# The wq loads on ScalarE's queue, and a last row tile whose residual, mean and product are formed elsewhere

**Profile.** One profiled execution on the slowest core, in us unless ns is written; L12 is line 12 of the kernel. 1 busy time (PEld: TensorE's weight loads), 2 busy tenths in 40 slices (PEclk: granted clock), 3 DMA queues, 4 the chain that ended last, 5 costly groups with the idle time before them and its releaser, 6 DMA issues.

```text
span 150.1 us, 2143 instructions; the slowest of 8 cores (149.0 to 150.1 us)
## 1 busy us (share of the span) xinstructions
PE 141.9 (95%) x650; PEld 117.1 (78%) x650; DVE 97.6 (65%) x158; ACT 59.3 (40%) x97; POOL 18.6 (12%) x40
## 2 busy tenths in 40 slices
PE   6989999999999999999999999999999999999940
PEld 6958788888888887888888888888888888888820
DVE  0455766999856996977779779885437427535441
ACT  3163828499645370152631437852220220220000
POOL 1000000000000003030200300000041341342511
PEclk9999999999999999999999999999999999999998
DMA  4999981005300000350532604600003322431111
GB/s 135 171 256 240 252 283 66 2 2 154 130 0 0 0 0 0 98 181 7 149 131 57 217 10 161 119 0 2 0 0 85 129 70 72 140 72 70 70 70 70
DMA packets 6443, 13.77 MB, mean 92 GB/s; under 512 B 672, under 2 KB 928, under 8 KB 6432
## 3 DMA queue, kind: packets, MB, share of 16 engines
q1 hardware_dynamic: 6288, 13.50, 30.8%
q10 hardware_dynamic: 144, 0.13, 0.3%
HBM read 11.53 MB, written 2.10 MB: 91 GB/s over the span
## 4 chain that ended last, share of the span: by engine, by line
PE 89%; DMA 4%; DVE 2%; ACT 1%; issue 1%; SPq 1%; POOLq 0%; DVEq 0%; ACTq 0%
PE ps L263 28%; PE ps L264 28%; PE ps L265 28%; DMA probs<-wk_t 4%; PE ps L291 1%; PE ps L295 1%; PE ps L299 1%; PE ps L306 1%; PE ps L318 1%; PE ps L313 1%; DVE stats L740 0%; DVE xt_raw L737 0%; ACT b_hi L527 0%; ACT b_hi L524 0%; POOLq L36 0%
## 5 line engine op out<-in xcount | busy, mean ns | idle before, releaser
L263 PE MATMUL ps<-b_hi 128*128 128x512 f32 x64 | 24.9, 389 | 0.0
L264 PE MATMUL ps<-b_lo,b_hi 128*128 128x512 f32 x64 | 24.9, 389 | 0.0
L265 PE MATMUL ps<-b_hi,b_lo 128*128 128x512 f32 x64 | 24.9, 389 | 0.0
L710 DVE TENSOR_TENSOR b_lo<-probs,b_hi 128x1024 fp32r<-128x1024 f32 x8 | 9.9, 1237 | 16.8 <-ACT b_hi L515 16.8
L515 ACT CAST b_hi<-probs 128x1024 fp32r<-128x1024 f32 x8 | 8.4, 1049 | 25.8 <-PE ps L265 25.8
L877 POOL TENSOR_TENSOR probs<-xt_raw,probs 128x512 f32<-128x512 f32 x4 | 5.2, 1298 | 78.4 <-ACT probs L488 78.4
L263 PEld LDWEIGHTS ps<-b_hi 128*128 128x128 f32 x64 | 12.0, 188 | 2.5
L265 PEld LDWEIGHTS ps<-b_hi,b_lo 128*128 128x128 f32 x64 | 12.0, 188 | 2.5
L264 PEld LDWEIGHTS ps<-b_lo,b_hi 128*128 128x128 f32 x64 | 12.0, 188 | 2.5
L263 PE MATMUL ps<-b_hi,s_hi 128*128 128x512 f32 x32 | 12.6, 393 | 0.0
L263 PE MATMUL ps<-xt_hi,a_hi 128*128 128x512 f32 x32 | 12.5, 391 | 0.0
(11 more groups left out here) (83 smaller groups left out, 252.7 us busy)
## 6 DMA issues: line engine op xcount, KB each, us to landing
xt_raw<-adj_t SPq DMA_DIRECT2D x8, 512.0 KB, 3.6
xt_raw<-x_t SPq DMA_DIRECT2D x8, 256.0 KB, 13.1
xt_raw<-x SPq DMA_DIRECT2D x8, 256.0 KB, 2.9
out<-xt_raw SPq DMA_DIRECT2D x8, 256.0 KB, 2.0
probs<-wk_t SPq DMA_DIRECT2D x4, 256.0 KB, 6.7
probs<-w SPq DMA_DIRECT2D x1, 1024.0 KB, 15.2
probs<-wq_t SPq DMA_DIRECT2D x3, 256.0 KB, 7.3
probs<-wq_t ACTq DMA_DIRECT2D x1, 128.0 KB, 3.3
```

Of the source, the lines that this page charges most:

```text
L263: pe.matmul(dst, left[0], right[0], start=first, stop=False, skip_group_check=onto)
L264: pe.matmul(dst, left[0], right[1], start=False, stop=False, skip_group_check=onto)
L265: return pe.matmul(dst, left[1], right[0], start=False, stop=last, skip_group_check=onto)
L710: nc.vector.tensor_tensor(p_lo[:, n % 2, :, :], probs[:, :, tile(n)], p_hi[:, n % 2, :, :].bitcast(F32), ALU.subtract).then_inc(p_split, 1)
```

**Old kernel.**

| | before |
|---|---|
| time, median of 2 runs | 151.74 us (151.45 to 152.03) |
| the profiled execution's own time | 151.6 us |
| its span, slowest core (all cores 149.0 to 150.1) | 150.1 us |
| PE busy | 141.9 us (95%) |
| DVE, ACT, POOL busy | 97.6, 59.3, 18.6 us |
| share of the chain that ended last: PE | 89% |
| the same: DMA, DVE, ACT | 4%, 2%, 1% |

**Computes.**

```python
# per graph: x [1024, 512] f32, adj [1024, 1024] int32; W, wq, wk [512, 512] f32
output = x @ W
q, k = x @ wq, x @ wk
alpha = jnp.maximum(q @ k.T, 0.0) * (adj != 0)
alpha = jax.nn.softmax(alpha, axis=0)      # axis=1 of the batched array
y = x + alpha @ output
m = jnp.mean(y, axis=-1, keepdims=True)
v = jnp.var(y, axis=-1, keepdims=True)
result = (y - m) / jnp.sqrt(v + 1e-5)
```

**Modification.** The three full wq tiles and the second half of wq's first tile are issued by ScalarE's queue, ahead of its first activation, instead of by SyncE's queue between the wk tiles. The last row tile gets its residual from TensorE: x is split into hi and lo, and two matmuls by an identity open the accumulation of the last product. Its statistics are read from PSUM; VectorE subtracts the mean from PSUM in an instruction of its own, and the product with the inverse deviation is cut into a left half on VectorE and a right half on ScalarE. GpSimd makes the diagonal at the start, ScalarE rounds it. The hunks that only declare names are left out (`left` and `right` are the two halves of the 512 columns, `x_hi` and `x_lo` lie in `xt_hi` and `xt_lo`, free by then).

```diff
@@ -97,6 +97,8 @@
         eps = sb("eps", [P, 1], F32)
         minus_half = sb("minus_half", [P, 1], F32)
         primer = sb("primer", [P, 1], F32)
+        diagonal = sb("diagonal", [P, P], F32)
+        identity = sb("identity", [P, P], F32R)
         ps = ctx.enter_context(nc.psum_tensor("ps", [P, 8, BANK], F32))
         a_ps = [ps[:, t, :] for t in range(KT)]
@@ -218,10 +232,6 @@
             for k in range(KT):
                 sp.dma_start(wqk_raw[:, 2 * k + 1, :], wk_t[tile(k), :]).then_inc(wk_loaded[k], DMA)
-                if k == 0:
-                    sp.dma_start(wqk_raw[:, 0, D // 2:], wq_t[tile(0), D // 2:]).then_inc(wq0_loaded[1], DMA)
-                else:
-                    sp.dma_start(wqk_raw[:, 2 * k, :], wq_t[tile(k), :]).then_inc(wq_loaded[k], DMA)
             for h in range(NH):
                 for k in range(KT):
                     sp.dma_start(xt_raw[:, k, half(h)], x_t[tile(k), half(h)]).then_inc(xt_loaded[h * KT + k], DMA)
@@ -246,7 +256,8 @@
                 if n < MT - 1:
                     sp.wait_ge(normed, n + 1)
                 else:
-                    sp.wait_ge(last_normed, 1)
+                    sp.wait_ge(left_normed, 1)
+                    sp.wait_ge(right_normed, 1)
                 sp.dma_start(out[tile(n), :], rows[:, n % XS, :]).then_inc(rows_stored[n % XS], DMA)
                 if n + XS < MT:
@@ -421,12 +432,19 @@
                 if n >= MIX:
                     pe.wait_ge(summed, n - MIX + 1)
+                if n == MT - 1:
+                    pe.wait_ge(identity_made, 1)
+                    pe.wait_ge(x_hi_done, 1)
+                    pe.matmul(mix_ps[n], identity[:, :], x_hi, start=True, stop=False)
+                    pe.wait_ge(x_split, 1)
+                    pe.matmul(mix_ps[n], identity[:, :], x_lo, start=False, stop=False)
                 for m in range(MT):
                     if n == 0:
                         pe.wait_ge(v_split, m + 1)
                     mm = passes(mix_ps[n], (p_hi[:, n % 2, m, :], p_lo[:, n % 2, m, :]),
-                                (v_hi[:, m, :], v_lo[:, m, :]), m == 0, m == MT - 1)
+                                (v_hi[:, m, :], v_lo[:, m, :]), m == 0 and n < MT - 1, m == MT - 1)
                 mm.then_inc(mixed, 1)
         @block.scalar
@@ -514,7 +532,11 @@
                     act.wait_ge(mixed, n - 1)
                 nc.scalar.copy(p_hi[:, n % 2, :, :], probs[:, :, tile(n)]).then_inc(p_hi_done, 1)
             act.dma_start(wqk_raw[:, 0, 0:D // 2], wq_t[tile(0), 0:D // 2]).then_inc(wq0_loaded[0], DMA)
+            act.dma_start(wqk_raw[:, 0, D // 2:], wq_t[tile(0), D // 2:]).then_inc(wq0_loaded[1], DMA)
+            for k in range(1, KT):
+                act.dma_start(wqk_raw[:, 2 * k, :], wq_t[tile(k), :]).then_inc(wq_loaded[k], DMA)
             act.wait_ge(constants, 2)
             nc.scalar.activation(primer[:, :], eps[:, :], ACT.Exp)
@@ -590,7 +612,21 @@
             for m in range(PAIRS - 1, MT):
                 split_v(m)
             for n in range(1, MT):
+                if n == 3:
+                    act.wait_ge(diagonal_cut, 1)
+                    nc.scalar.copy(identity[:, :], diagonal[:, :]).then_inc(identity_made, 1)
+                if n == MT - 1:
+                    act.wait_ge(v_done, MT)
+                    act.wait_ge(rows_loaded[n % XS], DMA * (MT // XS))
+                    nc.scalar.copy(x_hi, rows[:, n % XS, :]).then_inc(x_hi_done, 1)
                 split_p(n)
+            n = MT - 1
+            act.wait_ge(last_centred, 1)
+            act.wait_ge(rstd_done, MT)
+            nc.scalar.activation(rows[:, n % XS, right], rows[:, n % XS, right], ACT.Copy,
+                                 scale=rstd[:, n:n + 1]).then_inc(right_normed, 1)
         @block.vector
         def _(dve):
@@ -732,12 +768,16 @@
                 r = rows[:, n % XS, :]
-                dve.wait_ge(mixed, n + 1)
-                dve.wait_ge(rows_loaded[n % XS], DMA * (n // XS + 1))
-                nc.vector.tensor_tensor(r, mix_ps[n], r, ALU.add).then_inc(summed, 1)
-                dve.wait_ge(summed, n + 1)
-                nc.vector.bn_stats(stats[:, n, :], r).then_inc(stats_done, 1)
+                if n < MT - 1:
+                    dve.wait_ge(mixed, n + 1)
+                    dve.wait_ge(rows_loaded[n % XS], DMA * (n // XS + 1))
+                    nc.vector.tensor_tensor(r, mix_ps[n], r, ALU.add).then_inc(summed, 1)
+                    dve.wait_ge(summed, n + 1)
+                    nc.vector.bn_stats(stats[:, n, :], r).then_inc(stats_done, 1)
+                else:
+                    dve.wait_ge(mixed, n + 1)
+                    nc.vector.bn_stats(stats[:, n, :], mix_ps[n]).then_inc(stats_done, 1)
                 dve.wait_ge(stats_done, n + 1)
                 nc.vector.bn_aggr(moments[:, n, :], stats[:, n, :]).then_inc(moments_done, 1)
@@ -843,6 +883,10 @@
                 split_v(m)
             split_p(1)
             for n in range(MT):
+                if n + 2 == MT - 1:
+                    dve.wait_ge(x_hi_done, 1)
+                    nc.vector.tensor_tensor(x_lo, rows[:, (MT - 1) % XS, :], x_hi.bitcast(F32),
+                                            ALU.subtract).then_inc(x_split, 1)
                 if n + 2 < MT:
                     split_p(n + 2)
                 finish(n)
@@ -853,9 +897,14 @@
             nc.vector.tensor_scalar(var_eps[:, n:n + 1], moments[:, n, 1:2], EPS, None,
                                     ALU.add).then_inc(last_var_eps_done, 1)
+            nc.vector.tensor_scalar(rows[:, n % XS, :], mix_ps[n], moments[:, n, 0:1], None,
+                                    ALU.subtract).then_inc(last_centred, 1)
             dve.wait_ge(rstd_done, MT)
-            nc.vector.tensor_scalar(rows[:, n % XS, :], rows[:, n % XS, :], moments[:, n, 0:1], rstd[:, n:n + 1],
-                                    ALU.subtract, ALU.mult).then_inc(last_normed, 1)
+            dve.wait_ge(last_centred, 1)
+            nc.vector.tensor_scalar(rows[:, n % XS, left], rows[:, n % XS, left], rstd[:, n:n + 1], None,
+                                    ALU.mult).then_inc(left_normed, 1)
         @block.gpsimd
         def _(pool):
@@ -867,6 +916,10 @@
                            channel_multiplier=1).then_inc(warm_ready, 1)
             nc.gpsimd.memset(eps[:, :], EPS).then_inc(constants, 1)
             nc.gpsimd.memset(minus_half[:, :], -0.5).then_inc(constants, 1)
+            nc.gpsimd.memset(diagonal[:, :], 1.0).then_inc(ones_set, 1)
+            pool.wait_ge(ones_set, 1)
+            nc.gpsimd.affine_select(diagonal[:, :], diagonal[:, :], pattern=[[-1, P]], compare_op=ALU.is_equal,
+                                    fill=0.0, base=0, channel_multiplier=1).then_inc(diagonal_cut, 1)
             pool.wait_ge(constants, 2)
             for i in range(PAIRS):
```

More of the change, by code:

```diff
@@ L160, in graph_attention_layernorm @@
         p_split = sem("p_split")
+        ones_set = sem("ones_set")
+        diagonal_cut = sem("diagonal_cut")
+        identity_made = sem("identity_made")
+        x_hi_done = sem("x_hi_done")
+        x_split = sem("x_split")
         mixed = sem("mixed")
@@ L170, in graph_attention_layernorm @@
         last_var_eps_done = sem("last_var_eps_done")
-        last_normed = sem("last_normed")
+        last_centred = sem("last_centred")
+        left_normed = sem("left_normed")
+        right_normed = sem("right_normed")
+        x_hi, x_lo = xt_hi[:, 0, 0:D], xt_lo[:, 0, 0:D]
         def half(h):
@@ L177, in tile @@
             return slice(m * P, (m + 1) * P)
+        left, right = slice(0, D // 2), slice(D // 2, D)
         def x_block(r, c):
```

**Forecast.** TensorE was taken to bound the kernel from about 10 us to its last matmul, so only start and end could gain: 151.74 - 0.5 (end) - 0.1 (start) = 151.1 us, between 150.3 and 152.1 us.

**Outcome.** The kernel now needs 1.3% more time.

| | before | the change |
|---|---|---|
| time, median | 151.89 us (10 runs) | 154.3 us (11 runs) |
| ratio to before, 95% interval | | 1.0132 (1.0096 to 1.0167) |
| profiled execution: time, span of the slowest core | 151.6, 150.1 us | 153.71, 152.2 us |
| PE busy | 141.9 us | 143.9 us |
| last matmul's start to the end of the last product | 3.96 us | 3.05 us |

The change is slower by 1.3%, about 2 us; by the medians alone it would be 2.4 us. A ratio here is formed from each kernel's fast runs alone and is not the quotient of the two medians in a table.

The account below looks back on a forecast made before the run.

Parts of the forecast that it names:

- The bytes hardly come faster, the queues share them: Loads at the start: DMA engines were nearly all busy, so two queues share the bytes and wq1 may come later.
- I count 0.1 us of gain at the start: Wait of stage k = 1 for two casts, 0.68 us: could shrink by up to that, counted as 0.1 us gain.
- an earlier issue (half a microsecond): Loads at the start: with two queues wk1 and wq1 are issued about half a microsecond earlier.
- The strongest way to the other side: Start: wq falls 256 KB behind, wq1's hi cast over a microsecond later, gap 0.68 to 1.9 us, total 152.4 us.
- The end gains about 0.5 us: Last row tile, behind the last matmul: 0.79 - 0.45 + 0.15, about 0.5 us gained.
- two more matmuls: Last row tile: two matmuls enter the chain at 0.22 us from start to start, costing 0.45 us.
- The add: Last row tile: the residual add leaves the chain, 0.79 us from its start to that of the statistics.
- The halved product: Last instruction, 0.55 us: halves on VectorE (0.3 us) and ScalarE (0.35 us), both estimates; 0.15 us gain in the sum.

**Why the prediction was wrong.**

The prediction was 151.1 us, 0.6 us faster than the 151.74 us from which it started. It came out at 154.3 us against 151.89 us of before beside it, slower by a ratio of 1.0132 (1.0096 to 1.0167).

**The main cause.** Moving wq to ScalarE's queue took away the order in which wk and wq arrived. Before, one queue held wk and wq in turn. Afterwards two queues drained side by side and took turns packet by packet, and wq's first tile went as two transfers with rows of 1 KB, against 2 KB rows of wk. Between 2 and 8 us the two queues of one core moved 425 and 380 packets, but 0.78 MB on the queue of wk and 0.45 MB on the queue of wq. So wq's first tile was complete only when wk had moved about two tiles: on all eight cores its second half was cast 0.2 to 0.4 us after wk's second tile. By the same count wq's second tile comes 256 KB later than in turn, an estimate from the packets. With wq's first tile loaded as one transfer of 2 KB rows, and all else as in the change but for VectorE's wait, which is then for the whole tile, the kernel took 151.86 us instead of 154.3 us, ratio 0.9996, and wq's second tile was cast from 7.9 to 9.5 us instead of 9.4 to 10.3 us. With the loads all put back the ratio is 0.9969, so the 1 KB rows are about five sixths of the loss of 1.6% that the loads bring. The Trainium skill, DMA: Bandwidth & Descriptors, section Queues, rings and completion order, says that each DMA engine goes round-robin between the queues with work, at packet granularity, and its section Issuing engines are not separate DMA queues says that transfers of different issuers interleave on the same 16 engines; the trace agrees, by a mean over the cores of 1.25 MB moved in those 6 us with one main queue and 1.30 MB with two, and by the near equal packets.

**"The bytes hardly come faster, the queues share them": right.** In those 6 us the mean core moved 1.25 MB before and 1.30 MB after the change.

**"I count 0.1 us of gain at the start": the step that failed.** It should have been a loss of about 2.5 us on the slowest core: TensorE's second stage there began at 12.55 us instead of 9.97 us. I let an earlier issue (half a microsecond) and shared bandwidth cancel out. But a shared queue isn't neutral when one tile is wanted before the next. Over all cores the second stage of `wq wk^T` began at 10.2 to 12.6 us instead of 9.0 to 10.0 us.

**"The strongest way to the other side" named the right mechanism and was mis-sized.** It said that wq falls behind by a tile of 256 KB and that the gap before the second stage grows from 0.68 to 1.9 us, to 152.4 us in all. Two things were missing. The second half of wq's first tile came late too, and was cast between 5.6 and 8.3 us; five cores of eight broke off their first stage for it. And on the slowest core, core 3, TensorE's granted clock fell to 0.50 (1.2 GHz) behind two waits of 0.85 and 0.90 us: ten matmuls took 3.94 us there and 2.52 us on core 4, which had waited 1.26 and 1.07 us and kept its full clock, 1.4 us more. The slowest core that kept its clock ended at 151.5 us of span, 1.4 us behind before; the core that lost it ended 0.7 us later still. The eleven runs fit this: where the slowest core's mean clock was 0.991 or more they took 152.9 to 153.24 us (three runs), where it was 0.989 or less 153.71 to 155.2 us (eight). That is a sign only, because this mean also holds the clock during the dummy matmuls, and before it varied from 0.987 to 0.998 without such a cost. I had also taken that way as the unlikely one, without a row that spoke against it, and its 152.4 us lay outside my range of 150.3 to 152.1 us.

On the clock the Trainium skill, TensorE: Matmul & The Clock Gate, part The HAM clock gate, says that an idle TensorE drops from 2.4 to 1.2 GHz. On the slowest core the trace agrees: 1.00 in the stretch from 7 to 8 us, 0.50 from 9 to 11 us, behind the two waits. Core 4 waited longer, 1.26 and 1.07 us, and stayed at 1.00, so the wait alone does not decide it.

**"The end gains about 0.5 us": right, one term by luck.** With the changed end alone, and the loads as before, the kernel took 151.49 us against 151.93 us, ratio 0.9969 (0.9951 to 0.9987), 0.4 to 0.5 us less. From the last matmul's start to the last product's end it took 3.05 us instead of 3.96 us, 0.91 us less against the 0.94 us forecast; two more matmuls take back 0.45 us. The add was worth its 0.79 us. The halved product was to give 0.15 us (its own estimates, 0.55 less 0.35 us, say 0.20) and gave 0.04 us: ScalarE's half took 0.51 us, not the 0.35 us that I estimated from its cast of 512 columns. Another 0.08 us, which I had not counted, filled the gap: VectorE's first instruction started 0.49 us behind the start of the last matmul instead of 0.57 us.

**Other causes, ruled out.** With x_t and w held back until wk's second tile had landed, the kernel still took 154.32 us. With wk's later tiles held back instead, the late half arrived before 6 us on ScalarE's queue, so the queue itself isn't slow; but then wq ran ahead of wk and the kernel took 156.42 us. With only that half back on SyncE's queue, wk's second tile became the late one, and it took 153.55 us (151.91 to 154.4 us, ratio 1.0049).

**What adds up.** On the slowest cores of the two profiled executions the first product with x_t begins at 18.33 us before and 20.84 us after, +2.51 us:

```profile
18.33 0.47 PE L263 MATMUL ps<-xt_hi,a_hi 128*128 128x512 f32 x1
```

```profile
20.84 0.47 PE L274 MATMUL ps<-xt_hi,a_hi 128*128 128x512 f32 x1
```

From there to the last matmul's start it is 125.35 and 125.88 us, +0.53 us, of which 0.45 us are the identity matmuls. The end gives back 0.91 us, the store is within 0.03 us. That is +2.1 us, the spans' 150.1 to 152.2 us.

What stays open: why core 3 lost the clock after shorter waits than those of core 4, which kept it; why core 3 moved the fewest bytes of all; and what keeps two queues with 2 KB rows (0.9996, 0.9976 to 1.0016) a little behind one queue (0.9969, 0.9951 to 0.9987).

**What to carry to other kernels.**

When loads keep the DMA engines busy and are used one after another, as here, their order is worth more than a second queue: one queue in the order of need, or two only if both carry the same bytes per packet and the pairs are needed together. Compare packets and MB of each queue in the stretch where the first tile is awaited; a transfer of 1 KB rows beside one of 2 KB rows got the smaller share here. And price a late tile at the slowest core, with the half clock that may follow the wait, not at the profile's typical one.

**What the hardware showed that was not expected.**

- A transfer's row length sets its share against another queue: 0.78 to 0.45 MB with 1 KB rows on one side at first, 0.73 to 0.63 MB with 2 KB rows on both, at 425 to 380 and 393 to 338 packets.
- After the change, waits of 0.85 and 0.90 us with two matmuls between them were followed by a granted clock of 0.50, 1.2 GHz, on core 3, and longer ones by no fall on another core (core 4 waited 1.26 and 1.07 us and kept 1.00). In the kernel that held wk's later tiles back, a wait of 3.51 us was followed by fours of matmuls of 2.04 and 1.91 us, against 1.16 and 1.08 us at full clock.
- ScalarE's product of 256 columns from SBUF took 0.51 us, VectorE's 0.35 us. ScalarE's product of 512 columns with such a factor for each row takes 0.72 us, and its cast 0.62 us for 512 columns and 0.29 us for 128. Half or a quarter of the columns took more than half or a quarter of the time.
